# Score matmuls on 32-row tiles, and the causal mask moved from TensorE to VectorE and GpSimd

**Profile.** One profiled execution on the slowest core, in us unless ns is written; L12 is line 12 of the kernel. 1 busy time (PEld: TensorE's weight loads), 2 busy tenths in 40 slices (PEclk: granted clock), 3 DMA queues, 4 the chain that ended last, 5 costly groups with the idle time before them and its releaser, 6 DMA issues. The chain is left out here.

```text
span 1770.0 us, 28625 instructions
## 1 busy us (share of the span) xinstructions
PE 1654.1 (93%) x9666; PEld 1017.9 (58%) x9666; DVE 1098.7 (62%) x2686; ACT 1071.9 (61%) x1918; POOL 43.5 (2%) x45
## 2 busy tenths in 40 slices
PE   3798999999999999999949989999999999999997
PEld 2344445456885554568834434545678665545686
DVE  6673876883447787853237569677634578687242
ACT  1364557776557767876315545687764577777742
POOL 0000000000000000000000000010000000000000
PEclk8898989999999999999979899899999999999999
DMA  5000000000000000000000000000000000000000
GB/s 138 12 1 1 1 1 1 1 1 1 1 1 1 1 1 1 1 1 1 7 20 1 1 1 1 1 1 1 1 1 1 1 1 1 1 1 1 1 7 7
DMA packets 15036, 10.10 MB, mean 6 GB/s; under 512 B 6304, under 2 KB 12720, under 8 KB 14896
## 3 DMA queue, kind: packets, MB, share of 16 engines
q1 hardware_dynamic: 14672, 8.22, 1.7%
q0 software_dynamic: 224, 0.00, 0.0%
HBM read 7.17 MB, written 1.05 MB: 5 GB/s over the span
## 5 line engine op out<-in xcount | busy, mean ns | idle before, releaser
L1101 DVE TENSOR_REDUCE nmax<-ps 128x1 f32<-128x512 f32 (+3 forms) x1024 | 559.0, 585 | 117.3 <-PE ps L824 109.9
L947 ACT ACTIVATE wide<-ps 128x512 f32<-128x512 f32 (+3 forms) x1024 | 487.7, 522 | 206.1 <-PE ps L842 197.6
L824 PE MATMUL ps<-k_ops,q_lat 128*128 128x512 f32 (+7 forms) x640 | 266.4, 420 | 3.5 <-ACT wide L947 2.2
L842 PE MATMUL ps<-q_lat,k_ops 128*128 128x512 f32 (+3 forms) x640 | 253.5, 410 | 1.3 <-ACT wide L947 1.3
L998 ACT ACTIVATE wide<-ps,be_sb 128x512 f32<-128x512 f32 x256 | 167.5, 693 | 141.6 <-PE ps L888 138.4
L895 PE MATMUL ps<-we_sb,wide 128*128 128x128 f32 x2048 | 241.3, 276 | 3.7 <-ACT wide L998 1.6
L895 PEld LDWEIGHTS ps<-we_sb,wide 128*128 128x128 f32 x2048 | 235.3, 192 | 16.1 <-ACT wide L998 13.9
L854 PE MATMUL ps<-wide,va 128*16 128x512 f32 (+3 forms) x2048 | 230.7, 525 | 6.3 <-ACT wide L947 5.4
L1215 DVE SCALAR_TENSOR_TENSOR ctxs<-ps,gates,ctxs 128x128 f32<-128x128 f32 x256 | 72.0, 344 | 216.8 <-PE ps L895 216.8
L938 ACT ACTIVATE part<-ps,cst 128x512 fp32r<-128x512 f32 x160 | 109.7, 687 | 110.4 <-PE ps L781 108.3
L824 PE MATMUL ps<-k_ops,q_x 128*128 128x512 f32 (+3 forms) x384 | 164.8, 430 | 2.1 <-ACT wide L947 1.1
(11 more groups left out here) (182 smaller groups left out, 1833.6 us busy)
## 6 DMA issues: line engine op xcount, KB each, us to landing
wide<-L_ffn_We_dram SPq DMA_DIRECT2D x1, 2048.0 KB, 10.5
xs<-L_attn_a_x_dram SPq DMA_DIRECT2D x4, 256.0 KB, 3.4
out_dram<-xs SPq DMA_DIRECT2D x4, 256.0 KB, 2.3
cst<-const_dram SPq DMA_DIRECT2D x1, 691.0 KB, 4.2
wide<-L_attn_a_c_attn_w_dram SPq DMA_DIRECT2D x1, 192.0 KB, 4.2
wide<-L_attn_b_w_qkv_dram SPq DMA_DIRECT2D x1, 192.0 KB, 4.3
rows<-L_ffn_ln_g_dram SPq DMA_DIRECT2D x2, 64.0 KB
rows<-L_ffn_ln_b_dram SPq DMA_DIRECT2D x2, 64.0 KB
```

The lines of the kernel that those rows point to most:

```text
L824: pe.matmul(bank[:, 0:n], q[:, qt * P:(qt + 1) * P], k[:, 0:n], start=(kind == "ffn"), stop=True, skip_group_check=True)\
L842: pe.matmul(bank[:, lo:T], k[:, kt * P:(kt + 1) * P], q[:, lo:T], start=(kind == "ffn"), stop=True, skip_group_check=True)\
L947: act.activation(wide[:, slot, j, lo:T], bank_of(*name)[:, lo:T], ACT.Exp, scale=scale).then_inc(st_done, 1)
L1101: dve.tensor_reduce(nmax[:, s, j, qt:qt + 1], bank_of(*name)[:, 0:n], AX.X, ALU.max, negate=True).then_inc(sm_done, 1)
```

**Old kernel.**

- time, median of 3: 1777.95 us (1777.11 to 1780.3)
- profiled execution, span: 1770.0 us, 28625 instructions
- TensorE matmul busy: 1654.1 us (93%), 9666 instructions
- TensorE weight load busy: 1017.9 us (58%)
- VectorE busy: 1098.7 us (62%), 2686 instructions
- ScalarE busy: 1071.9 us (61%), 1918 instructions
- GpSimd busy: 43.5 us (2%), 45 instructions

**Reference program.**

```python
x = x + attn_a(layernorm(x))   # latent 32 a head, rope; causal
x = x + ffn(layernorm(x))      # attention of 16 heads x 8, then 8 experts of 512
x = x + attn_b(layernorm(x))   # 16 heads x 8; causal
x = x + ffn(layernorm(x))

scores = einsum('bhsk,bhtk->bhst', Q, K) / sqrt(d_k)
scores = where(causal, scores, -inf)          # attn_a and attn_b only
probs = softmax(scores, axis=-1)
attn = einsum('bhst,bhtk->bhsk', probs, V)
```

**Modification.** In the three layers that are not latent, keys stay packed as the queries are (`k_x`), and each head's score matmul contracts over its own 32 rows only; the order of the "max" matmuls puts the four heads side by side. The spread copies and the zeroed key tiles go. No layer has mask matmuls: VectorE adds the mask in the instruction that takes the (negated) maximum, and GpSimd zeroes the triangle above the diagonal in the exponentials ("cut") before "av" reads them. The scheduler's durations and weights are new, so the order of all tasks is another.

```diff
-LEAD, GRAIN, SWITCH = 47976, 100, 0
+LEAD, GRAIN, SWITCH = -237384, 50, 0
...
+def max_order(kind):
+    if kind == "latent":
+        return [(j, qt) for j in range(GH) for qt in range(QT)]
+    return [(j, qt) for qt in range(QT) for j in range(GH)]
...
-                for j in range(GH):
-                    add("act", ("spread", s, L, g, j), SPREAD, ("dve", ("pk", s, L, g)), used,
-                        ("act", ("spread", s, L, g, j - 1)) if j else None)
...
+                if kind != "ffn":
+                    add("pool", ("cut", s, L, g, kt), CUT, ("act", ("st", s, L, g, kt, GH - 1)))
...
-        q_x = sb("q_x", [P, 2, T], F32R)
-        k_ops = sb("k_ops", [P, 2, 2, GH, T], F32R)
+        q_x = sb("q_x", [P, 2, 2, T], F32R)
+        k_x = sb("k_x", [P, 2, 2, T], F32R)
+        k_ops = sb("k_ops", [P, 2, GH, T], F32R)
...
+                        if what == "cut":
+                            g, kt = name[3:]
+                            pool.wait_ge(st_done, read("scores", "st", s, L, g, kt, GH - 1))
+                            tri = wide[:, PLAN.slot["av", s, L, g, kt], :, kt * P:(kt + 1) * P]
+                            pool.affine_select(tri, tri, pattern=[[0, GH], [1, P]], compare_op=ALU.is_ge,
+                                               fill=zero, base=0, channel_multiplier=-1).then_inc(cut, 1)
...
-                            if kind == "latent":
-                                q, k = q[0:96], k[0:96]
+                            lo, hi = (0, 96) if kind == "latent" else (32 * j, 32 * j + 32)
+                            q, k = q[lo:hi], k[lo:hi]
                             bank = open_bank(*name)
                             n = T if kind == "ffn" else (qt + 1) * P
-                            if kind != "ffn":
-                                pe.matmul(bank[:, n - P:n], ident_bf[:], mask_bf[:, 0, :], start=True,
-                                          stop=False, skip_group_check=True)
                             pe.matmul(bank[:, 0:n], q[:, qt * P:(qt + 1) * P], k[:, 0:n],
-                                      start=(kind == "ffn"), stop=True, skip_group_check=True)\
+                                      start=True, stop=True, skip_group_check=True)\
                                 .then_inc(sm_full, 1)
...
-                            if kind != "ffn":
-                                pe.matmul(bank[:, lo:lo + P], ident_bf[:], mask_bf[:, 1, :], start=True,
-                                          stop=False, skip_group_check=True)
+                            if kind != "latent":
+                                q, k = q[32 * j:32 * j + 32], k[32 * j:32 * j + 32]
                             pe.matmul(bank[:, lo:T], k[:, kt * P:(kt + 1) * P], q[:, lo:T],
-                                      start=(kind == "ffn"), stop=True, skip_group_check=True)\
+                                      start=True, stop=True, skip_group_check=True)\
                                 .then_inc(st_full, 1)
...
+                            if kind != "ffn":
+                                pe.wait_ge(cut, count("cuts", "cut", s, L, g, kt))
...
-                            dve.tensor_reduce(nmax[:, s, j, qt:qt + 1],
-                                              bank_of(*name)[:, 0:n], AX.X, ALU.max,
-                                              negate=True).then_inc(sm_done, 1)
+                            scores, low = bank_of(*name)[:, 0:n], nmax[:, s, j, qt:qt + 1]
+                            if kind == "ffn":
+                                dve.tensor_reduce(low, scores, AX.X, ALU.max, negate=True).then_inc(sm_done, 1)
+                            else:
+                                dve.tensor_tensor_reduce(scores, scores, c("mask_end")[:, T - n:T],
+                                                         -1.0, 3e38, ALU.add, ALU.min, low).then_inc(sm_done, 1)
```

More of the change, by code:

```diff
@@ L42 @@
 M_ROW_LAT = 96
-LEAD, GRAIN, SWITCH = 47976, 100, 0
-SOON = {"apply": -88373, "av": 10395, "be2": -17408, "bias": 63213, "cT": 77115, "end": 9923,
[4 rows of a table removed]
+LEAD, GRAIN, SWITCH = -237384, 50, 0
+SOON = {"apply": -291134, "av": -1821432, "be2": -1939773, "bias": 2852433, "cT": -383740, "cut":
+        1710626, "end": -941133, "fold": 1329175, "gT": -1405730, "gate": 1184369, "h": -715953,
+        "lift": 1301133, "m1k": -179365, "m1q": 976014, "m2k": -152213, "m2q": -286546, "mT":
+        2624146, "max": 970, "norm": -72388, "o": -815927, "oT": 1170717, "pk": -391275, "pq":
+        -1011084, "rt": -1862568, "split": 400675, "st": 778901, "sum": 514640, "top": -2038430,
+        "v": -1526407, "wo": -3134512, "yT": -376355, "z": -1325567, "zT": -3310100}
 def constants():
@@ L68, in constants @@
     put("ident", eye)
-    put("mask_qk", np.where(i[None, :] > i[:, None], np.float32(NEG), np.float32(0)))
-    put("mask_kq", np.where(i[:, None] > i[None, :], np.float32(NEG), np.float32(0)))
+    put("mask_end", np.concatenate([np.zeros((P, T - P), np.float32),
+                                    np.where(i[None, :] > i[:, None], np.float32(NEG), np.float32(0))], 1))
     exponent = np.arange(0, LAT, 2, dtype=np.float32) / np.float32(LAT)
@@ L101 @@
 CONST, CONST_AT = constants()
-PASS, TURN, ROWS = 216, 430, 880
+PASS, TILE, TURN, ROWS = 216, 70, 430, 880
 LATENCY = {"pe": 198, "dve": 200, "act": 200, "pool": 80}
-SPREAD = 520
+TAIL = 150
+CUT = 1200
 TABLE = 1300
+def max_order(kind):
+    if kind == "latent":
+        return [(j, qt) for j in range(GH) for qt in range(QT)]
+    return [(j, qt) for qt in range(QT) for j in range(GH)]
 def sequence_tasks(s):
@@ L119, in span @@
         def span(n):
-            return PASS * n // QT + (106 if kind != "ffn" else 0)
+            return PASS * n // QT if kind == "latent" else 40 + TILE * n // QT
         here = (s, L)
@@ L135, in sequence_tasks @@
             if kind != "latent":
-                for n, free in (("pq", used), ("pk", ("act", ("spread", s, L, g - 1, GH - 1)) if g else None)):
+                for n in ("pq", "pk"):
                     name = (n, s, L, g)
@@ L139, in sequence_tasks @@
                     add("act", name, 575, ("pe", name))
-                    add("dve", name, 663, ("act", name), free)
-                for j in range(GH):
-                    add("act", ("spread", s, L, g, j), SPREAD, ("dve", ("pk", s, L, g)), used,
-                        ("act", ("spread", s, L, g, j - 1)) if j else None)
+                    add("dve", name, 663, ("act", name), used)
             else:
@@ L156, in sequence_tasks @@
                         add("dve", two, 663, ("act", two), used)
[L157 to L168, removed]
+            order = None
+            for j, qt in max_order(kind):
+                n = QT if kind == "ffn" else qt + 1
+                name = ("max", s, L, g, j, qt)
+                made = [("m2q", s, L, g, j), ("m2k", s, L, g, j)] if kind == "latent" else \
+                    [("pq", s, L, g), ("pk", s, L, g)]
+                add("pe", name, span(n), *(("dve", x) for x in made), order)
+                add("dve", name, 65 + 133 * n, ("pe", name), ("dve", ("fold", s, L, g - 1)) if g else None,
+                    ("dve", order[1]) if order else None)
+                order = ("pe", name)
             fold, up = ("fold", s, L, g), ("mT", s, L, g)
@@ L187, in sequence_tasks @@
                     ("pe", ("av", s, L, g - 1, 0)) if g else None
-                add("pe", name, 4 * PASS * w // QT + 60, ("act", ("v", *here)), ("act", ("st", s, L, g, kt, GH - 1)), prev)
+                add("pe", name, 4 * PASS * w // QT + 200, ("act", ("v", *here)), ("act", ("st", s, L, g, kt, GH - 1)), prev,
+                    ("pool", ("cut", s, L, g, kt)) if kind != "ffn" else None)
             add("act", ("av", s, L, g, 0), 480, ("pe", ("av", s, L, g, 0)), ("pe", ("oT", s, L, g - 1)) if g else None)
@@ L196, in sequence_tasks @@
             add("dve", ("wo", *here), 1330 if kind == "latent" else 602, ("pe", ("wo", *here)))
-            if kind == "latent" and s == 1:
-                add("pool", ("zero", *here), 3500, ("pe", ("cT", *here)))
             add("dve", ("end", *here), 0, ("dve", ("wo", *here)))
@@ L230, in sequence_tasks, with after_end @@
     return t
+def after_end(task):
+    eng, name = task
+    tiled = eng == "pe" and name[0] in ("max", "st") and LAYERS[name[2]] != "latent"
+    return LATENCY[eng] + (TAIL if tiled else 0)
 class Plan:
@@ L242 @@
                "stats": ("dve", ("norm", "wo", "sum")), "applied": ("dve", ("apply",)),
-               "folds": ("dve", ("fold",)), "shifts": ("act", ("lift",)), "spreads": ("act", ("spread",)),
+               "folds": ("dve", ("fold",)), "cuts": ("pool", ("cut",)), "shifts": ("act", ("lift",)),
                "zs": ("dve", ("z",)), "z_highs": ("act", ("split",)), "z_lows": ("dve", ("split",)),
@@ L256, in __init__ @@
         tasks["dve", ("norm", 1, 0)] = (ns, before + [("dve", ("oT", 0, 0, NG - 1))])
```

(50 more changed lines are left out.)

**Predicted.** TensorE was taken to bound the kernel, at full granted clock: 1778 - 128 (masks) - 145 (tiles) + 50 (mode changes) + 15 (VectorE's maxima) + 10 (triangles) = 1580 us, range 1510 to 1670.

**Outcome.** New time over old: 1.054, so slower.

The kernel after took 1875.45 us (median of 4, 1853.8 to 1880.87) against 1777.53 us before: ratio 1.054, 95% interval 1.048 to 1.061. It is slower by about 98 us, where 1580 us had been forecast. The forecast range (1510 to 1670 us) missed it.

What follows compares the result with a forecast made beforehand.

Steps and rivals of the forecast that it cites:

- The tiles: Non-latent score matmuls on TensorE: 1536 moved to 32-row tiles, at an estimated 0.11 us each, save about 145 us.
- changes of mode: TensorE's array changing between tiled and whole operation where the other sequence's work cuts in: 50 us given back.
- The way to slower that was named: Every interleaved lone tile drains the array, a score matmul costs 0.40 us, not 0.23: about 1950 us; slower, chance 0.05.
- So a mask costs 0.125 us, and 1024 cost 128 us.: TensorE's removed mask matmuls, priced by a masked pair's 0.36 us against 0.23 us for an unmasked matmul: 128 us saved.
- ScalarE's copies: ScalarE loses 192 copies, 118 us, said to help in attention stretches; no term of its own in the sum.
- VectorE's part: VectorE's 512 masked maxima gain an operand, about 0.06 us each, 30 us; half in busy attention stretches, so 15 us added.
- GpSimd's triangles: POOL's 128 triangles delay value matmuls and hold their buffers; the other sequence covers most, 10 us added.

**Why the prediction was wrong.**

**The main cause: the 32-row tiles lost TensorE its clock.** The granted clock is the share of 2.4 GHz that TensorE was given. The kernel after ran at a mean granted clock of 0.860, before at 0.964; the records show 527 us at 1.2 GHz against 130 us. With these tiles turned back into whole-array matmuls, and the list and order of instructions kept, the kernel took 1709 us at clock 0.957: 166 us less than with tiles, and 3.7% less than before. With the tiles alone put into the kernel before, all else and all values the same, the clock fell from 0.964 to 0.818. Bare streams show the cause without a kernel around: whole matmuls and 32-row tiles, both paced by the same reads of VectorE and ScalarE (0.29 us a matmul), ran at the full and at the half level; a gapless stream of tiles in one row group stood at the half level too (0.424 us each), and four row groups in turn at the full one (0.056 us each). Tiles of 64 rows gave 1834 us at clock 0.901, in between. Mode changes as such are not what lowered it: 444 of them, put among whole-array matmuls, left the clock at 0.971. The Trainium skill, "TensorE: Matmul & The Clock Gate", section "What's actually happening", says that the gate follows how busy the array has recently been. The gapless stream of one row group differs from what that sentence leads one to expect: it was never without a matmul and was granted half.

**How much each part weighs, an estimate.** Span times mean granted clock gives what the span would be at the full level, if every loss of clock lengthened it in proportion. The four executions of the kernel after fit that (1852.2 us at 0.871, 1869.9 at 0.862, 1877.8 at 0.860, 1879.3 at 0.855: products 1607 to 1615). Those of the whole-array variant do not quite: 1698.4 us at 0.977 and 1708.1 at 0.957 give products of 1659 and 1635. So the products are good to some 25 us, and the column of what the clock took is rather an upper estimate where the loss is small. Each row is one execution.

| kernel | span us | clock | product us | lost to the clock us |
|---|---|---|---|---|
| before | 1770.0 | 0.964 | 1706 | 64 |
| after | 1877.8 | 0.860 | 1615 | 263 |
| after, whole-array scores | 1708.1 | 0.957 | 1635 | 73 |
| the same, with mode changes put back | 1817.4 | 0.971 | 1765 | 53 |
| after, 64-row tiles | 1828.1 | 0.901 | 1647 | 181 |
| before, tiles alone added | 2171.4 | 0.818 | 1776 | 395 |

By this estimate the work shrank by 91 us from before to after and the clock took 199 us more: together 108 us, the difference of the two spans.

**The step that failed first was one that was not there.** The prediction read granted clock 1.00 in the stretches where TensorE is the bound and carried it over to the new kernel. The sum had no term for the clock. The missing term is some 200 us by the estimate above, larger than any in the sum, and without it the change would by the same estimate have been a gain of 91 us.

**The tiles: forecast at 0.11 us each, saving 145 us, with 50 us given back for changes of mode.** The saving was about right and the price too low, apart from the clock. Four tiles side by side take 0.056 us each, better than assumed. But a bank comes free only when VectorE has read it (0.68 us) or ScalarE (0.61 us), so the 1536 tiles fell into 444 runs, 218 of them of one tile. At full clock, a score matmul that follows another started 0.13 us after it with tiles and 0.245 us after it in the whole-array variant, on average; over 1092 such steps that is about 125 us. The step into a run of tiles took 0.35 us instead of 0.23 and the step out of it 0.38 instead of 0.30, together 0.2 us a run or about 90 us. Both sums are estimates from the distances in two traces. They agree with the products above, where tiles and whole-array scores come out nearly even (1615 against 1635 us). In bare streams a change cost about 0.2 us each way (four tiles and a whole matmul in turn: 0.86 us a round where 0.45 would do). Put back into the whole-array variant by opening 444 runs with a 4-column tile, the changes and these openers took 119 us, 0.27 us for each run. The Trainium skill, "TensorEngine Tiling (Array Packing)", section "Key Properties", states that changing the tiling mode drains TensorE; the trace agrees, with the whole matmul ahead of a lone tile at 0.33 us and the tile at 0.42 us, against 0.23.

**The way to slower that was named: every lone tile drains the array, about 1950 us, at a chance of 5%.** The drain is real, but by these estimates it is not what made the kernel slower: at full clock its price was about covered by what the tiles save. Tiles alone, added to the kernel before with its mask matmuls between them, took 2173 us; that is 403 us more, of which by the product estimate some 330 us were the clock's and 70 us what the tiles cost besides. The chance of 5% for slower was much too low, and the cost that would have earned more was not on the list.

**"So a mask costs 0.125 us, and 1024 cost 128 us."** The removal does help, by less. Everything but the tiles (no masks, no spread copies, new order) brought 3.7%, about 65 us, though the 118 us of ScalarE's copies went as well. The price was read from one pair of 512 columns. Summed over the whole trace, from each start to the next start without idle time, TensorE spent 616 us on all score matmuls with their masks before and 574 us in the whole-array variant: 42 us, 0.04 us a mask. That comes from two traces of different order and is not shown by a run of its own. VectorE's part was mis-sized as well: the masked maximum of 512 columns is 707 + 139 ns, 162 ns more than before instead of 60; but it hardly matters, since without the mask the whole-array variant took 1700 instead of 1709 us. GpSimd's triangles took 0.63 us each, and the value matmuls waited 4 us for them in all, where 10 us had been put on it.

**What to carry to other kernels.**

A row tile pays when its neighbours in the other row groups run at the same moment; count how many banks are free together when it starts, and not how many tiles there are. Price a mode change (here 0.2 us each way) against the matmul that it surrounds (0.23 us). Before a full matmul is replaced by a narrow one in a stage that TensorE bounds, ask what the granted clock will do: a zero-padded 128-row matmul that keeps 2.4 GHz can be cheaper than a 32-row one that does not.

**What the chip showed that was not expected.**

- A gapless stream of 512-column matmuls on one row group of 32 rows: granted clock 0.50, 0.424 us each. Four row groups in turn: 1.00, 0.056 us each.
- Whole matmuls at the pace of their readers, 0.291 us each, keep 1.00; 32-row tiles at the same pace, 0.294 us each, get 0.50.
- One whole matmul and one tile in turn run at 0.50 with 0.72 us each, 3.2 times a dense whole matmul, although every second one uses all rows. Mode changes spread among whole matmuls left the clock at 0.971. What tells the two apart was not tested.
- VectorE's add-and-reduce is followed by a separate read of the accumulator, 139 ns each time.
